# Routing of a first mixture moved among attention tiles, spectra of a filter moved ahead of expert blocks, register values declared in range

### What is the reference?

```python
x = x + tanh(g_xattn[0]) * L0_xattn(layernorm(x), ctx)      # attention with LoRA, 512 + 32 keys, one head of 128
x = x + tanh(g_ffn[0])   * L0_ffn(layernorm(x))             # 32 experts in 4 groups, best 2 groups, top 8; one shared
x = x + tanh(g_xattn[1]) * L1_xattn(layernorm(x), ctx, mask)
x = x + tanh(g_ffn[1])   * L1_ffn(layernorm(x))             # 8 experts of width 512, top 2
x = x + tanh(g_xattn[2]) * L2_xattn(layernorm(x), ctx)      # rfft, product with a filter's spectrum, irfft
x = x + tanh(g_ffn[2])   * L2_ffn(layernorm(x))             # 32 experts, top 4, capacity
x = x + tanh(g_xattn[3]) * L3_xattn(ctx, ctx, layernorm(x))
x = x + tanh(g_ffn[3])   * L3_ffn(layernorm(x))             # 16 experts, top 2, one shared

# the routing of L0_ffn
scores = sigmoid(x @ gate_w.T)
choice = scores + gate_bias
group_scores = top_k(choice.reshape(T, 4, 8), 2)[0].sum(-1)
masked = where(group in top_k(group_scores, 2), choice, 0)
idx = top_k(masked, 8)[1]
w = 2.5 * scores[idx] / (scores[idx].sum() + 1e-20)

# the filter of L2_xattn
w_f = rfft(weight[None] * (ctx.mean(1) @ kp_w.T + kp_b)[:, :, None], n=512, axis=2)
y = irfft(rfft(q, axis=1) * w_f.transpose(0, 2, 1), n=512, axis=1)
```

### What was edited?

Three parts. (1) The first mixture's batch 0 is turned, scored and routed at tiles 7 to 14 of the attention in place of 12 to 15 and after; the normalisations of batches 1 to 3 for the mixture are made in the attention too (before: in the mixture), and inside the mixture the routing of the next batch begins earlier (units 4 to 13 in place of 8 to 14), the output of the batch before is turned and added later. (2) The five spectra are made at one step, 17, ahead of the blocks, in two banks by turns, in place of five steps among the blocks; the transform matrices are loaded before the first rows. (3) Register values read from the tables are declared to be within a range, with no check at run time; GpSimd's bound for the scattered store is put in a register once.

```diff
-SPEC1 = [LOOP1 + 12 + 2 * i for i in range(5)]
+SPECTRA = 5
...
+        def bounded(value, last):
+
+            return nc.s_assert_within(value, 0, last, skip_runtime_bounds_check_because="the block table is clamped when it is made")
...
-        NORM_AT, OUT_AT, XN_AT, ADD_AT, XHI_AT, XLO_AT, SCORE_AT = 0, 2, 3, 3, 5, 6, 8
-
-        ROUTE_AT = [(8, 9, 10, 11, 12, 13, 13), (16, 16, 16, 17, 18, 19, 20), (8, 8, 8, 9, 10, 11, 12), (8, 8, 8, 9, 10, 11, 12)]
-        COUNT_AT = 10
-        WEIGH_AT = [14, 21, 14, 13]
-        COMBT_AT = [16, 24, 16, 15]
-        PE_BACK, PE_XN, PE_LOGITS, PE_RUN = 0, 2, 5, 11
-        PE_COMB = [13, 21, 13, 12]
+        NORM_AT, OUT_AT, XN_AT, TAIL_XT_AT, PE_TAIL_XT = 0, 2, 3, 5, 2
+        XHI_AT, XLO_AT, SCORE_AT = {0: 3, 2: 5}, {0: 3, 2: 6}, {0: 4, 2: 8}
+
+        ROUTE_AT = {0: (5, 6, 7, 9, 10, 11, 11, 12, 12), 2: (8, 8, 8, 8, 8, 9, 10, 11, 12)}
+        WEIGH_AT = {0: 13, 2: 14}
+        COMBT_AT = {0: 15, 2: 16}
+        PE_XN, PE_LOGITS, PE_RUN, PE_COMB = {0: 0, 2: 2}, {0: 1, 2: 5}, 11, {0: 12, 2: 13}
+
+        def pe_back(l, b):
+            return 5 if l == 0 and b < B - 1 else 0
+
+        def add_at(l, b):
+            return 8 if l == 0 and b < B - 1 else 3
...
-                row = sp.value_load(tabi[part][0:1, 64 + p:65 + p])
+                row = bounded(sp.value_load(tabi[part][0:1, 64 + p:65 + p]), ROWS1 - 128)
...
-                e = sp.value_load(tabi[part][0:1, p:p + 1])
+                e = bounded(sp.value_load(tabi[part][0:1, p:p + 1]), E1 - 1)
...
+            sp.wait_ge(q["x_done"], x_num(2, 3))
+            sp.dma_start(dft, a["consts"][:, C_DFT:].rearrange("p (m h) -> p m h", m=N_DFT)).then_inc(d_const, 16)
             for j in range(NB1 + ROWS_AHEAD):
...
-                if j == XL - 1:
-                    sp.wait_ge(q["x_done"], x_num(2, 3))
-                    sp.dma_start(dft, a["consts"][:, C_DFT:].rearrange("p (m h) -> p m h", m=N_DFT)).then_inc(d_const, 16)
...
+            last_row = pool.to_reg(2 * B * S - 1)
...
-                                        xe3[:, j % XE, 0:128], None, bounds_check=2 * B * S - 1,
+                                        xe3[:, j % XE, 0:128], None, bounds_check=last_row,
...
# TensorE, chain1
-                if g in SPEC1:
-                    i = SPEC1.index(g)
                     pe.wait_ge(d_const, 32)
-                    pe.wait_ge(q["w_sb"], i + 1)
-                    m = (FWD_RE_E, W_IM_E, W_RE_E2, FWD_RE_O, FWD_IM_O)[i]
-                    mm(U[0][:, :], dft[:, m, :], tap, True, True).then_inc(q["w_ps"], 1)
+                    for i, m in enumerate((FWD_RE_E, W_IM_E, W_RE_E2, FWD_RE_O, FWD_IM_O)):
+                        pe.wait_ge(q["w_sb"], max(i, 1))
+                        mm(U[(i + 1) % 2][:, :], dft[:, m, :], tap, True, True).then_inc(q["w_ps"], 1)
...
# TensorE, the experts of both layers
-                            experts[i] = pe.value_load(tabi[2][0:1, i:i + 1])
+                            experts[i] = bounded(pe.value_load(tabi[2][0:1, i:i + 1]), E3 - 1)
...
-                            experts1[i] = pe.value_load(tabi[i // NP1][0:1, i % NP1:i % NP1 + 1])
+                            experts1[i] = bounded(pe.value_load(tabi[i // NP1][0:1, i % NP1:i % NP1 + 1]), E1 - 1)
...
# TensorE, attention
+                        if stages > 1:
+                            if i == 7:
+                                xt_in(1, 0)
+                            if i == 9:
+                                logits(0, 0)
...
-                        if stages > 1:
-                            if i == 12:
-                                xt_in(1, 0)
-                            if i == 13:
-                                logits(0, 0)
...
# VectorE, attention
+                        if stages > 1:
+                            if i == 7:
+                                lo_x(0, 0)
+                            if i == 9:
+                                route_scores(0, 0)
                         if i < NQ0:
                             weights0(i)
-                        if stages > 1 and i == 13:
-                            lo_x(0, 0)
                         probs0_out(i)
                         if i >= 1:
                             update0(i - 1)
-                        if i % 4 == 2 and i < 8:
-                            norm(0, i // 4 + 2)
+                        if i in (2, 3):
+                            norm(0, i)
                         if stages > 1:
+                            if i == 5:
+                                moments(1, 0)
+                            if i == 6:
+                                scale_rows(1, 0)
+                            if i == 8:
+                                moments(1, 1)
                             if i == 9:
-                                moments(1, 0)
+                                scale_rows(1, 1)
                             if i == 10:
-                                scale_rows(1, 0)
-                            if i == 14:
-                                route_scores(0, 0)
                                 route_pairs(0, 0)
-                            if i == 15:
+                                route_rounds(0, 0)
+                            if i == 11:
                                 route_groups(0, 0)
+                            if i == 12:
+                                route_masks(0, 0)
                                 route_top(0, 0)
+                            if i == 13:
                                 route_mark(0, 0)
                                 route_chosen(0, 0)
+                                route_weigh(0, 0)
+                            if i == 14:
+                                route_end(0, 0)
+                                moments(1, 2)
+                            if i == 15:
+                                scale_rows(1, 2)
                     update0(15)
                     if stages > 1:
-                        route_weigh(0, 0)
-                        route_end(0, 0)
+                        norm(1, 3)
```

More of the change, by code:

```diff
@@ L449, in build @@
                    (5, 1), (5, 2), (5, 3)]
-        X_ORDER = [n for n in NORMS if n[0] != 4]
+        X_ORDER = [(0, 0), (0, 1), (0, 2), (1, 0), (0, 3)] + [n for n in NORMS[5:] if n[0] != 4]
         def norm_num(s, b):
@@ L465, in xn_row, with xn_place @@
                 return wk[:, 5 - b, 128 * k:128 * k + 128]
-            return freq[b % 2][:, k, :] if s == 4 else xn[:, TB * (b % 2) + k, :]
+            return freq[b % 2][:, k, :] if s == 4 else xn[:, TB * xn_place(s, b) + k, :]
+        def xn_place(s, b):
+            return b if s == 1 else b % 2
         def wait_low(eng, k):
@@ L598, in _ @@
                 sp.wait_ge(q["xet_ps"], j - XL + 1)
-                row = sp.value_load(tabi[2][0:1, 64 + i:65 + i])
+                row = bounded(sp.value_load(tabi[2][0:1, 64 + i:65 + i]), ROWS3 - 128)
                 sp.dma_start(xe3[:, j % XE, :], s3[bass.ds(row, 128), :]).then_inc(d_xe[j % XL], 16)
@@ L800, in _ @@
                     if s == 0:
-                        rsqrt(1, 0)
+                        for b in range(B):
+                            rsqrt(1, b)
                     continue
@@ L807, in _ @@
                             chain(b * NC[2] + c)
-                        if b + 1 < B and c == NORM_AT:
+                        if l == 2 and b + 1 < B and c == NORM_AT:
                             rsqrt(s, b + 1)
@@ L954, in chain1 @@
                         exp_route1(n)
-                if g == TAP1 + 1:
+                if g == TAP1:
                     act.wait_ge(q["w_ps"], 1)
                     act.activation(tap, U[0][:, :], ACT.Copy).then_inc(q["w_sb"], 1)
[L958 to L961, removed]
+                    for i in range(SPECTRA):
+                        act.wait_ge(q["w_ps"], i + 2)
+                        act.activation(spec[:, i, :], U[(i + 1) % 2][:, :], ACT.Copy).then_inc(q["w_sb"], 1)
                 if at1(g, "xt5"):
@@ L1085, in _ @@
                             weights0(i)
+                        if stages > 1:
+                            if i == 7:
+                                pre_x(0, 0)
+                            if i == 9:
+                                pre_score(0, 0)
                         if i < 15:
@@ L1093, in _ @@
                                 project_out(i // 4 + 1, i % 4 - 1)
-                        if stages > 1:
-                            if i == 12:
-                                pre_x(0, 0)
-                            if i == 14:
-                                pre_score(0, 0)
                 elif s in (4, 6):
@@ L1145, in _ @@
                             if b + 1 < B:
-                                if c == XHI_AT:
+                                if c == XHI_AT[l]:
                                     pre_x(l, b + 1)
-                                if c == SCORE_AT:
+                                if c == SCORE_AT[l]:
                                     pre_score(l, b + 1)
```

(34 more changed lines are left out.)

### Where does the old version spend its time?

The page is one execution under the profiler, slowest core; times in us unless marked ns, Lnnn a source line. Parts: engine busy times, 40 slices in busy tenths (PEclk is TensorE's granted clock), DMA queues, the critical chain, the costliest instruction groups (busy, mean ns, idle before and its releaser), DMA issues.

```text
span 877.6 us, 14107 instructions
## 1 busy us (share of the span) xinstructions
PE 754.7 (86%) x3936; PEld 536.6 (61%) x3936; DVE 560.9 (64%) x1813; ACT 375.4 (43%) x834; POOL 390.2 (44%) x381
## 2 busy tenths in 40 slices
PE   6999789999999878875997887999989887988885
PEld 3577656666767545665887885565555553645553
DVE  3377778878788278863533766978767644524554
ACT  0244244444445335524554434456455564213331
POOL 2000034545455435372764434555455663345661
PEclk8899989999999879955999998999999999899998
DMA  5023999800000311015677642000600000022325
GB/s 144 13 61 110 337 332 333 260 1 1 0 1 1 89 20 31 18 38 177 190 213 213 188 116 55 1 1 1 174 13 10 10 13 13 17 59 80 88 53 144
DMA packets 74396, 79.36 MB, mean 90 GB/s; under 512 B 17769, under 2 KB 61424, under 8 KB 74194
## 3 DMA queue, kind: packets, MB, share of 16 engines
q1 hardware_dynamic: 68112, 69.49, 27.4%
q0 software_dynamic: 5024, 8.54, 2.9%
q10 hardware_dynamic: 1186, 0.43, 0.2%
HBM read 40.48 MB, written 39.85 MB: 92 GB/s over the span
## 4 chain that ended last, share of the span: by engine, by line
PE 57%; DVE 23%; issue 7%; ACT 4%; POOL 3%; DMA 3%; SPq 1%; ACTq 0%; POOLq 0%; DVEq 0%
PE psum L1172 52%; DVE hb L2305 2%; DVE hb L2306 1%; POOL s L740 1%; DVE hb L2303 1%; DVE mr L1970 1%; DVE const L1926 1%; PE psum L1231 1%; POOL s L718 1%; PE psum L1621 1%; PE psum L1691 1%; DMA chosen<-in_mask_1x1xSxS_ik 1%; DVE l_lo L1886 1%; DVE wk L1927 1%; DMA l_hi<-y 1%
## 5 line engine op out<-in xcount | busy, mean ns | idle before, releaser
L677 POOL TENSOR_TENSOR h_lo<-hb,h_hi 128x512 fp32r<-128x512 f32 x68 | 87.8, 1294 | 119.7 <-ACT h_hi L905 119.6
L1172 PE MATMUL psum<-xt_hi,wa_hi 128*128 128x512 f32 x272 | 129.0, 474 | 13.1 <-DVE hb L2306 8.4
L745 POOL DMA_INDIRECT y<-xn x93 | 92.3, 993 | 77.7 <-DVE xn L2062 37.2
L887 ACT ACTIVATE hb<-psum 128x512 f32<-128x512 f32 x136 | 81.0, 595 | 81.5 <-PE psum L1172 81.3
L1172 PE MATMUL psum<-xt_lo,wa_hi 128*128 128x512 f32 x272 | 108.4, 399 | 0.0
L672 POOL TENSOR_TENSOR hb<-hb,wsb 128x512 f32<-128x512 f32 x64 | 82.1, 1283 | 56.2 <-DVE hb L2303 49.3
L1172 PEld LDWEIGHTS psum<-xt_hi,wa_hi 128*128 128x128 f32 x272 | 52.7, 194 | 36.0 <-DVE hb L2306 14.1
L2303 DVE TENSOR_TENSOR hb<-hb,psum 128x512 f32<-128x512 f32 x68 | 46.0, 684 | 39.9 <-ACT hb L887 29.4
L1172 PE MATMUL psum<-hb,wa_hi 128*128 128x512 f32 x136 | 70.9, 602 | 0.5 <-POOLq L674 0.5
L1172 PE MATMUL psum<-l_lo,l_hi 128*128 (+1 forms) x204 | 57.1, 380 | 10.9 <-issue 5.6
L1172 PEld LDWEIGHTS psum<-xt_lo,wa_hi 128*128 128x128 f32 x272 | 52.5, 193 | 16.1 <-issue 7.5
(11 more groups left out here) (353 smaller groups left out, 1714.6 us busy)
## 6 DMA issues: line engine op xcount, KB each, us to landing
s<-l_lo SPq DMA_DIRECT2D x20, 1386.0 KB, 16.8
l_hi<-in_pack SPq DMA_DIRECT2D x24, 322.0 KB, 3.3
l_lo<-in_pack SPq DMA_DIRECT2D x22, 322.0 KB, 3.7
xn<-s SPq DMA_DIRECT2D x93, 66.0 KB
stage<-in_pack SPq DMA_DIRECT2D x13, 256.0 KB, 2.6
y_in<-y SPq DMA_DIRECT2D x8, 256.0 KB, 4.0
l_hi<-y SPq DMA_DIRECT2D x8, 256.0 KB, 5.0
stage<-in_L_ffn_W SPq DMA_DIRECT2D x12, 128.0 KB, 2.3
```

What stands on the lines that cost most here:

```text
L677: pool.tensor_tensor(h_lo[:, k % 3, :], hb[:, k % 4, :], h_hi[:, k % 3, :].bitcast(F32), ALU.subtract).then_inc(q["hlo_pool"], 1)
L745: pool.indirect_dma_start(y3, bass.IndirectOffsetOnAxis(xe3[:, j % XE, 128:129].bitcast(I32), 0), xe3[:, j % XE, 0:128], None, bounds_chec ...
L887: act.activation(hb[:, k % 4, :], G[k % 2][:, :], ACT.Silu).then_inc(q["sg_done"], 1)
L1172: return pe.matmul(o, l, r, start=start, stop=stop, skip_group_check=True)
```

### How fast was the old version?

| what | value |
|---|---|
| time, median of 3 runs | 880.02 us (879.59 to 883.28) |
| profiled execution, its own time | 879.37 us |
| its span in the trace | 877.6 us |
| busy over the span: PE, DVE, ACT, POOL | 754.7, 560.9, 375.4, 390.2 us |
| stretch 170 to 217 us (one batch of the first mixture): PE busy, DVE busy, granted clock | 43.66, 39.56 us, 1.00 |
| share of the chain that ended last: PE, DVE, issue, ACT, POOL, DMA | 57, 23, 7, 4, 3, 3% |
| longest wait of PE between blocks of the second layer, at 482.44 us | 5.84 us |

### What was expected?

TensorE or the work feeding it was taken to set the pace at all three places. Savings of 7 + 4 + 1 + 3 = 15 us, less 1 us for gains ending in the next wait, gave 866 us, between 857 and 875.

### Faster or slower?

New time over old: 0.9852, so faster.

The changed kernel takes 867.53 us (median of 4, 864.43 to 870.33), the kernel before in the same comparison 879.81 us (878.27 to 883.28). The ratio is 0.9852, with a 95% interval of 0.9824 to 0.9880: 1.2 to 1.8% faster. The profiled execution has a span of 865.3 us, against 877.6 us.

What follows compares the result with a forecast made beforehand.

Steps and rivals of the forecast that it cites:

- Range checks: Last layer's experts: cutting checks on both GpSimd and TensorE saves 0.05 to 0.1 us for each of 47 blocks, about 3 us.
- Spectra and transform matrices: Second layer's blocks: five spectra moved ahead save 4 us, the transform matrices' load leaving the start of the blocks about 1 us.
- The step that failed: Second layer's spectrum blocks: TensorE sets the pace, 2.65 us against 1.79 us for a plain block, so 4.3 us go.
- Routing: End of first attention and first mixture: spreading routing and normalisations over earlier tiles gives 7 us less together.
- the waits of 2.03 and 5.34 us: End of first attention: TensorE waits for the mixture's routing on VectorE; most of the 7.4 us would go.
- the 3 us I counted: First mixture: a lighter, more spread VectorE gives about 1 us in each of the first three batches.
- the price in the attention: First attention: about 3 us come back, from some 7 us more VectorE work and the last batch's normalisation.
- The way to the other side: Attention and mixture: VectorE and routing waits cost 10 us, checks turn out free; about 884 us; slower given 0.04.

### Why the forecast of the time was right, and most of its terms were not

**The main cause.** The kernel got 1.5% faster, and 12.3 us shorter by its spans, mainly because TensorE no longer checks the range of the expert numbers it reads into registers (two checks and a register operation for each block): 9.4 of the 12.3 us. The last layer's 47 blocks took 70.32 us from the first result to the last store, and take 60.89 us. With TensorE's checks alone taken from the kernel before, they took 61.44 us and the kernel was 1.3% faster (ratio 0.9870, 0.9809 to 0.9931). With two checks added to each block in place of taken away, they took 76.49 us and the kernel was 1.05% slower (1.0068 to 1.0142). The same cost, up and down: some 0.08 us for one check in a block of 1.49 us. The checks themselves are the smaller part of what went away; the register operation ahead of one of them took another 0.21 us of TensorE's sequencer, by the trace. No run took it away by itself.

**The total.** Forecast were 866 us, in a range of 857 to 875; measured were 867.53 us. That it held was luck: a term that was three times too small made good two that were too large.

**Range checks, forecast at 3 us: 9.4 us in the trace.** This is the term of the sum that was mis-sized. I read that GpSimd and TensorE keep nearly the same period in the last experts and concluded that only a cut on both would count, with 0.05 to 0.1 us for a block. Measured are 0.2 us for a block. The same period meant that one followed the other: in the kernel before, every store started 0.77 us after its result, within 0.02 us, in 34 of the 35 blocks from the 9th to the 43rd, as an engine does that waits. TensorE led. It stood idle for 0.2 us before each block's widest product; in 24 of the blocks the profile names nothing that it waited for, in the others VectorE or ScalarE, which had just finished. That gap was its own sequencer's: it is gone where the checks are gone. Taking away GpSimd's register write alone brought each store 0.5 us closer to its result and left the blocks at 70.41 us. What the profile had put down to issuing on GpSimd (17.8 us) then read as waiting for results (32.2 us in place of 14.5 us). With TensorE free, GpSimd is next: its stores stand 1.29 us apart, 0.98 us of work and 0.30 us of gap, and end the gain there. So of the 0.37 us a block that went from TensorE's sequencer (0.21 us and twice 0.08 us) the kernel got 0.2 us. How GpSimd holds TensorE back is not shown. The program lets it do so through the row buffers, which SyncE may fill again only when a store has landed; but SyncE waited for stores in the kernel before too (19.8 us between 790 and 845 us, 14.7 us in the changed one), and no run changed the number of buffers.

The Trainium skill, "Perfetto Trace Analysis", section "DMA Instruction — SWDGE (GPSIMD)", says that the end reported for such a store is that of writing its descriptors, not that of moving its data. The trace agrees: the last store's row lasts 0.98 us, and its piece on the chain to the landing 2.10 us. By that page the 0.98 us would be GpSimd's own time, and not the memory's; no run here tells the two apart.

In the second layer the same checks, four for each block, cost nothing that shows: the stretch took 69.81 us without them (69.04). TensorE runs 17 weight loads for each block there, 1.9 us without a gap once the scatters are over, and before that GpSimd is full; no run tells which of the two hides the checks. Nor did the declared ranges change anything on SyncE, whose instructions are the same.

**Spectra and transform matrices, forecast at 5 us: about 1 us.** The step that failed is that TensorE sets the pace of the blocks that carried a spectrum. It was busy 3.5 us less with the spectra alone moved (63.26 in place of 66.79 us), and the stretch did not get shorter: 70.09 us, against 69.04 to 70.50 us in five traces with the spectra among the blocks. In those blocks GpSimd runs a store and a scatter each, 2.57 us back to back, in the kernel before as well; so a spectrum of 0.86 us could fit into TensorE's spare time. I compared a block with a spectrum (2.65 us) with a plain one from a later time, when the scatters were over (1.79 us), and took all of the difference for the spectrum. What was gained shows in the blocks and the wait for weights behind them together: 73.35 to 73.97 us in the three traces with the spectra ahead, 74.38 to 75.98 us in the five without. The wait itself (3.83 us in place of 5.84 us) is no measure of it, as it also fell to 4.08 us with GpSimd's register alone; in it SyncE holds the next loads until the stores of the first half have landed (4.8 us in the kernel before, 3.1 us with either of these changes). Whether the spectra cost time where they stand now is open: the second attention with the steps ahead of the blocks took 112.17 to 115.21 us with them and 112.05 to 116.37 us without.

**Routing, forecast at 7 us: 3.4 us.** That the waits of 2.03 and 5.34 us would go was right for the longer one; the other is still 2.21 us. The mixture gave more than the 3 us I counted, 5.87 us. Too small was the price in the attention: forecast at 3 us, it is some 8 us. The last product of the attention ends 9.7 us later, 1.75 us of it from a later start. Of the rest, 5.5 us are new waits of TensorE and 2.3 us more busy time for the same products, some of it at the lower clock after such a wait. VectorE is not full there (7.85 us busy of the 10 us from 60 to 70 us), but its work has a fixed order, and what is moved in stands ahead of the maxima that the next tiles need: a second normalisation right behind the first put a maximum off by 3.6 us, and TensorE waited 2.55 us at the scores of the seventh tile; with that normalisation made two tiles later, in a step that held other statistics already, it was 5.1 us, and the wait 3.48 us at the scores of the ninth. No run spread the work so that a tile had room for it, so whether it could be had for less is open. Attention and mixture together take 3.4 us less, and 3.9 us less with this part alone. Its kernel time could not be told from no change (ratio 0.9990, 0.9956 to 1.0024).

**The way to the other side** named a VectorE in the attention that holds back each tile by half a microsecond, TensorE waiting in the mixture's new order, 10 us in all, and checks that turn out free. The attention did grow, by 8 us, in a few waits and not at each tile; the mixture got shorter; and the checks, far from free, decided.

### What carries over to other kernels?

When two engines show the same period, measure the lag of each store behind its result: here the follower had the same lag each time (0.77 us) and took over the other's period, while the engine that was full kept one period of its own (1.29 us) and its lag was longer and went up and down (0.83 to 1.02 us in the changed kernel, 1.83 to 2.05 us with only TensorE's checks gone). Taking work from each engine alone, and adding some, settled it. A gap put down to issuing ahead of short products is worth a look at what the sequencer does there: the same register operations and range checks cost 0.2 us a block in the last layer and nothing that showed in the second. And price a piece of work taken from a loop in the iterations where it stands, with the other engines' load of those iterations, not against iterations from elsewhere.

### What did the runs show of the hardware that was not expected?

- A range check of a register on TensorE takes about 0.08 us of its sequencer (two more for each of 47 blocks: 1.49 to 1.64 us a block), and the register operation ahead of it 0.21 us (median of 43 in the trace before).
- A register write between the wait and the scattered store of GpSimd delays the store by 0.5 us after its result (0.77 and 0.28 us), and yet costs no throughput: with it or without it, stores with a backlog stand 1.29 us apart (with only TensorE's checks gone, and in the changed kernel).
- TensorE's clock fell from 2.4 GHz to its lower level, 1.2 GHz, for a while after a wait of 2.55 us in one execution (mean 0.83 of full speed from 60 to 70 us) and did not after the same wait in another (1.00); with the normalisation made two tiles later it fell after the wait of 3.48 us (0.90 from 70 to 80 us). The Trainium skill, "TensorE: Matmul & The Clock Gate", section "HAM oscillation — how this bites in real kernels", tells of matrix work that restarts at the lower clock after waiting for data; the traces here show it after two of these three waits.
- The second attention, the same program in five traces, took 112.05 to 116.37 us, at a mean granted clock of 0.77 to 0.73. Parts worth less than that need stretch lengths, not kernel times.
